# One of the 16 exponentials of each attention unit is moved from ScalarE to VectorE, and the expert work is rescheduled

### Which function is being tuned?

```python
xn = layernorm(x)
def wl_step(acc, wl):                      # 16 channels
    cpm, iw = wl                           # cos(phase) per channel and head, weight
    scores = einsum('bhqd,bhkd->bhqk', Q * m, K * m) * SCALE
    scores = scores * cos(KERR * scores * scores)
    attn = softmax(scores, axis=-1)
    return acc + einsum('bhqk,bhkd->bhqd', attn, V) * iw
x = x + (acc / 16) @ Wo + bo + experts(xn) # top-1 of 8 experts, capacity 640, relu
```

### Which lines change?

ScalarE now makes 15 exponentials per unit. VectorE makes the sixteenth, in four chunks of 128x1024, each by seven operations: one scales to base-2 exponent and mantissa bits and converts to integer, two split the bits, and four multiply two quadratic polynomials of the mantissa with the exponent. They are spread over steps 0 to 14 of a unit (`D_OPS_AT`). TensorE multiplies each chunk with V into a bank of its own; this last group is copied and turned in step 1 of the next unit (`LATE`), and the groups are regrouped as 3, 3, 3, 3, 3, 1 channels, so that GpSimd sums 9 and 7 channels where it summed 8 and 8. The turning of the row maxima shares the bank of the other transposes. The indirect transfers go four at a time, each behind a count of exponentials, and the experts move from units 4 to 11 to units 8 to 15.

```diff
+    DCOLS = 4 * SEQ
+    DCHUNKS = COLS // DCOLS
+    DOPS = 7
+    MANT = 2.0**23
+    LOG2E = float(np.log2(np.e))
+    FLOOR = -127.0 * MANT
+    QUAD = (-2.20121121, 14.14633, 2.04406053, 2.66350)
...
+    WA = W - 1
+    SPAN = (range(0, 9), range(9, W))
+    LONGER = max(len(span) for span in SPAN)
...
+        d_scaled = sb("d_scaled", [P, DCOLS], i32)
+        d_mantissa = sb("d_mantissa", [P, DCOLS])
+        d_out = [sb(f"d_out{i}", [P, DCOLS]) for i in range(2)]
 
...
-        banks = [ctx.enter_context(nc.psum_tensor(f"bank{i}", [P, BANK], f32)) for i in range(7)]
-        bank_b = ctx.enter_context(nc.psum_tensor("bank_b", [P, 2 * BANK], bf16))
+        banks = [ctx.enter_context(nc.psum_tensor(f"bank{i}", [P, BANK], f32)) for i in range(8)]
         pv_bank, tr_bank, sc_bank, x_bank = banks[0:2], banks[2], banks[3:5], banks[5:7]
+        d_bank = banks[7]
+        turned_max = tr_bank[:, 0:P // 2].bitcast(bf16)
 
...
+                    link(ins)
+                    nc.gpsimd.tensor_scalar(cd[:, :], cw[:, :].rearrange("p (u w) -> p u w", w=W)[:, :, WA], LOG2E * MANT, None, ALU.mult)
 
...
-            def pool_scatter(pool, c):
+            HALF_CH = CH // 2
+
+            def pool_scatter(pool, c, after=None):
 
                 if c == 0:
                     pool.wait_ge(index_ready, 3)
-                for t in range(c * CH, (c + 1) * CH):
+                for t in range(c * HALF_CH, (c + 1) * HALF_CH):
+                    if after is not None:
+                        pool.wait_ge(exp_done, after + 2 * (t % HALF_CH))
                     pool.indirect_dma_start(out=slots_dram, out_offset=bass.IndirectOffsetOnAxis(
...
+            def pool_gather(pool, c, after=None):
 
                 if c == 0:
                     pool.wait_ge(fc_out, 16 * (E + 1))
+                for t in range(c * HALF_CH, (c + 1) * HALF_CH):
+                    if after is not None:
+                        pool.wait_ge(exp_done, after + 2 * (t % HALF_CH))
+                    pool.indirect_dma_start(out=got[:, t, :], out_offset=None, in_=expert_dram,
+                                            in_offset=bass.IndirectOffsetOnAxis(ap=idx_gather[:, t:t + 1], axis=0)
+                                            ).then_inc(gathered[c // 2], 16)
+
+            def pool_combine(pool, c):
+
                 s = slice(c * CH, (c + 1) * CH)
-                got = region[:, :].rearrange("p (t d) -> p t d", d=D)
-                for t in range(c * CH, (c + 1) * CH):
-                    pool.indirect_dma_start(out=got[:, t, :], out_offset=None, in_=expert_dram,
-                                            in_offset=bass.IndirectOffsetOnAxis(ap=idx_gather[:, t:t + 1], axis=0)).then_inc(gathered[c], 16)
...
-            def pe_turn_max(pe, u):
+            def pe_turn_max(pe, u, before=0):
                 pe.wait_ge(split, 4 * u + 4)
                 pe.wait_ge(nm_copied, u + 1)
-                nc.tensor.transpose(bank_b[:, 0:P], nm_parts[:, :], identb[:, :]).then_inc(nm_turned, 1)
+                if before:
+                    pe.wait_ge(turned_copied, before + 1)
+                nc.tensor.transpose(turned_max, nm_parts[:, :], identb[:, :]).then_inc(nm_turned, 1)
 
...
+            def pe_products(pe, u, par, w):
+
+                q, n = GROUP_OF[w], u * WA + w
+                slot, bank = w - FIRST_OF[q], pv_bank[(u * (GROUPS - 1) + q) % 2]
                 opens, closes = slot == 0, w == LAST_OF[q]
                 pe.wait_ge(v_staged, u + 1)
-                pe.wait_ge(exp_done, u * W + w + 1)
+                pe.wait_ge(exp_done, n + 1)
                 if opens:
-                    pe.wait_ge(pv_copied, u * GROUPS + q + 1)
+                    pe.wait_ge(pv_copied, u * GROUPS + q + (1 if q >= 2 else 0))
                 for half in range(2):
                     for kt in range(QT):
                         for j in range(GR):
                             blk = (2 * j + half) * QT + kt
                             at = LEAD + blk * VC - slot * OC
                             ins = nc.tensor.matmul(bank[VC * j:VC * (j + 1), half * SEQ:(half + 1) * SEQ], Vst[par][:, at:at + VC],
-                                                   Pr[rr][:, blk * SEQ:(blk + 1) * SEQ], start=opens and half == 0 and kt == 0,
+                                                   Pr[n % RING][:, blk * SEQ:(blk + 1) * SEQ], start=opens and half == 0 and kt == 0,
                                                    stop=closes and half == 1 and kt == QT - 1)
                 ins.then_inc(pv_done, 1)
 
+            def pe_d_products(pe, u, par, c):
+
+                n, half, kt = u * DCHUNKS + c, c // QT, c % QT
+                pe.wait_ge(d_step, DOPS * (n + 1))
+                if c == 0:
+                    pe.wait_ge(pv_copied, u * GROUPS + 2)
+                for j in range(GR):
+                    at = LEAD + ((2 * j + half) * QT + kt) * VC
+                    ins = nc.tensor.matmul(d_bank[VC * j:VC * (j + 1), half * SEQ:(half + 1) * SEQ], Vst[par][:, at:at + VC],
+                                           d_out[n % 2][:, j * SEQ:(j + 1) * SEQ], start=c == 0, stop=c == DCHUNKS - 1)
+                ins.then_inc(d_multiplied, 1)
+
+            def dve_d_exp(dve, u, par, i):
+
+                c, op = divmod(i, DOPS)
+                n = u * DCHUNKS + c
+                r1, s1, r2, s2 = QUAD
+                made = DOPS * n
+                half, kt = c // QT, c % QT
+                out_ = d_out[n % 2]
+                if op == 0:
+                    if c == 0:
+                        dve.wait_ge(sc_read, scores_read(u))
+                    src = T[par][:, :].rearrange("p (j b k) -> p j b k", j=GR, k=SEQ)[:, :, half * QT + kt, :]
+                    ins = nc.vector.tensor_scalar(d_scaled[:, :].rearrange("p (j k) -> p j k", k=SEQ), src, cd[:, u:u + 1], FLOOR, ALU.mult, ALU.max)
+                elif op == 1:
+                    dve.wait_ge(d_step, made + 1)
+                    ins = nc.vector.tensor_scalar(d_mantissa[:, :].bitcast(i32), d_scaled[:, :], 0x007FFFFF, 0x3F800000,
+                                                  ALU.bitwise_and, ALU.bitwise_or)
+                elif op == 2:
+                    ins = nc.vector.tensor_scalar(d_scaled[:, :], d_scaled[:, :], 0x40000000, 0x7F800000,
+                                                  ALU.bitwise_xor, ALU.bitwise_and)
+                elif op == 3:
+                    dve.wait_ge(d_step, made + 2)
+                    if n >= 2:
+                        dve.wait_ge(d_multiplied, n - 1)
+                    ins = nc.vector.scalar_tensor_tensor(out_[:, :], d_mantissa[:, :], r1, d_mantissa[:, :], ALU.add, ALU.mult)
+                elif op == 4:
+                    ins = nc.vector.scalar_tensor_tensor(d_mantissa[:, :], d_mantissa[:, :], r2, d_mantissa[:, :], ALU.add, ALU.mult)
+                elif op == 5:
+                    dve.wait_ge(d_step, made + 4)
+                    ins = nc.vector.scalar_tensor_tensor(out_[:, :], out_[:, :], s1, d_scaled[:, :].bitcast(f32), ALU.add, ALU.mult)
+                else:
+                    dve.wait_ge(d_step, made + 6)
+                    ins = nc.vector.scalar_tensor_tensor(out_[:, :], d_mantissa[:, :], s2, out_[:, :], ALU.add, ALU.mult)
+                ins.then_inc(d_step, 1)
+
             def dve_products(dve, u, q):
 
-                dve.wait_ge(pv_done, u * W + LAST_OF[q] + 1 + 2)
+                if q == GROUPS - 1:
+                    dve.wait_ge(d_multiplied, (u + 1) * DCHUNKS)
+                    src = d_bank
+                else:
+                    dve.wait_ge(pv_done, u * WA + LAST_OF[q] + 1 + 2)
+                    src = pv_bank[(u * (GROUPS - 1) + q) % 2]
                 dve.wait_ge(turned, u * GROUPS + q + 1)
-                nc.vector.tensor_copy(pv_s[q % 2][:, :], pv_bank[q % 2][:, :]).then_inc(pv_copied, 1)
-
-            def pe_turn(pe, u, q):
+                nc.vector.tensor_copy(pv_s[q % 2][:, :], src[:, :]).then_inc(pv_copied, 1)
+
+            def pe_turn(pe, u, q, nm):
                 pe.wait_ge(pv_copied, u * GROUPS + q + 1 + 2)
                 pe.wait_ge(turned_copied, u * GROUPS + q + 1)
+                pe.wait_ge(nm_copied, min(nm, UNITS - 1) + 2)
                 for i in range(BANK // P):
                     ins = nc.tensor.transpose(tr_bank[:, i * P:(i + 1) * P], pv_s[q % 2][:, i * P:(i + 1) * P], ident[:, :])
                 ins.then_inc(turned, 1)
 
             def dve_turned(dve, u, q):
 
...
-            FIRST_OF = (0, 3, 6, 8, 11, 14)
-            LAST_OF = (2, 5, 7, 10, 13, 15)
+            FIRST_OF = (0, 3, 6, 9, 12, 15)
+            LAST_OF = (2, 5, 8, 11, 14, 15)
             GROUPS = len(FIRST_OF)
             GROUP_OF = tuple(sum(w > last for last in LAST_OF) for w in range(W))
-            TURN_AT = {min(last + 1, W - 1): q for q, last in enumerate(LAST_OF)}
+            TURN_AT = {last + 1: q for q, last in enumerate(LAST_OF[:-1])}
+            LATE = 1
 ```

(152 more changed lines are left out.)

3 lines of the change are left out of this document (1 added, 2 removed).

### Where does the old version spend its time?

One profiled execution on the slowest core, in us unless ns is written; L12 is line 12 of the kernel. 1 busy time (PEld: TensorE's weight loads), 2 busy tenths in 40 slices (PEclk: granted clock), 3 DMA queues, 4 the chain that ended last, 5 costly groups with the idle time before them and its releaser, 6 DMA issues. The chain is left out here.

```text
span 1938.1 us, 42813 instructions
## 1 busy us (share of the span) xinstructions
PE 1383.3 (71%) x18990; PEld 838.1 (43%) x18990; DVE 776.1 (40%) x1452; ACT 1866.0 (96%) x553; POOL 458.6 (24%) x513
## 2 busy tenths in 40 slices
PE   4786777888888888666666666666666666666665
PEld 2354444555555555344343434334334434343443
DVE  7445564444454444333333333333334333333222
ACT  3799998999999999999999999999999999999995
POOL 6122451221121122136722122122112112212111
PEclk8799998999999999999999999999999999999998
DMA  6000112111001100001100000000000000000001
GB/s 198 14 14 25 57 45 62 40 40 40 14 28 39 40 21 21 14 11 27 36 13 14 14 8 7 14 14 14 14 13 2 14 14 14 14 13 2 7 12 29
DMA packets 44985, 49.89 MB, mean 26 GB/s; under 512 B 6725, under 2 KB 37359, under 8 KB 44799
## 3 DMA queue, kind: packets, MB, share of 16 engines
q1 hardware_dynamic: 42463, 42.91, 7.2%
q0 software_dynamic: 2048, 4.20, 0.8%
q10 hardware_dynamic: 288, 0.00, 0.0%
HBM read 30.96 MB, written 15.73 MB: 24 GB/s over the span
## 5 line engine op out<-in xcount | busy, mean ns | idle before, releaser
L918 ACT ACTIVATE Pr<-T,cw 128x4096 f32<-128x4096 f32 x512 | 1843.6, 3695 | 9.5 <-PE bank L883 8.6
L883 PE MATMUL bank<-Pr,Vst 128*32 128x256 f32 x16384 | 993.6, 382 | 476.8 <-ACT Pr L918 295.8
L883 PEld LDWEIGHTS bank<-Pr,Vst 128*32 128x32 f32 x16384 | 576.9, 109 | 799.3 <-issue 615.1
L841 DVE COPY T<-bank 128x512 f32<-128x512 f32 x252 | 174.3, 692 | 504.8 <-PE bank L835 504.8
L924 POOL TENSOR_TENSOR gain<-rsum,iw_s 128x128 f32<-128x128 f32 x63 | 25.4, 403 | 1377.7 <-DVE rsum L914 1377.7
L825 DVE TENSOR_REDUCE negmax<-bank 128x2 f32<-128x512 f32 x256 | 165.1, 687 | 214.6 <-PE bank L819 214.2
L892 DVE COPY pv_s<-bank 128x512 f32<-128x512 f32 x192 | 131.4, 684 | 189.9 <-PE bank L883 189.8
L909 DVE COPY OT<-bank 128x432 f32<-128x432 f32 (+1 forms) x192 | 106.1, 552 | 120.5 <-PE bank L898 120.3
L898 PE MATMUL bank<-ident,pv_s 128*128 128x128 f32 x768 | 118.7, 277 | 24.3 <-DVE pv_s L892 24.3
L933 POOL TENSOR_TENSOR terms<-terms 128x512 f32<-128x512 f32 x126 | 128.2, 1017 | 9.9
L928 POOL TENSOR_TENSOR terms<-OT,gain 128x1024 f32<-128x1024 f32 x63 | 124.7, 1979 | 4.9
(11 more groups left out here) (168 smaller groups left out, 483.4 us busy)
## 6 DMA issues: line engine op xcount, KB each, us to landing
Ks<-qk_parts SPq DMA_DIRECT2D x31, 288.0 KB
Qs<-qk_parts SPq DMA_DIRECT2D x93, 96.0 KB
work<-in_L_ffn_w_dram SPq DMA_DIRECT2D x16, 256.0 KB, 3.9
qk_parts<-Pr SPq DMA_DIRECT2D x8, 384.0 KB, 2.9
qk_parts<-work SPq DMA_DIRECT2D x8, 384.0 KB, 3.2
dispatched<-T SPq DMA_DIRECT2D x5, 512.0 KB, 4.6
region<-dispatched SPq DMA_DIRECT2D x8, 320.0 KB, 3.8
expert_out<-work SPq DMA_DIRECT2D x8, 320.0 KB, 2.8
```

The costliest lines, as they stand in the source:

```text
L841: nc.vector.tensor_copy(T[par][:, ds(p * BANK, BANK)], sc_bank[rr][:, :]).then_inc(sc_read, 1)
L883: ins = nc.tensor.matmul(bank[VC * j:VC * (j + 1), half * SEQ:(half + 1) * SEQ], Vst[par][:, at:at + VC], Pr[rr][:, blk * SEQ:(blk + 1) * ...
L918: nc.scalar.activation(Pr[rr][:, :], T[par][:, :], ACT.Exp, scale=cw[:, ds(g, 1)]).then_inc(exp_done, 1)
```

### How fast was the old version?

| | |
|---|---|
| time, median of 3 | 1938.81 us (1938.71 to 1939.38) |
| the profiled execution | 1939.8 us, span 1938.1 us |
| ScalarE (ACT) busy | 1866.0 us, 96% |
| TensorE (PE) matmul busy | 1383.3 us, 71% |
| VectorE (DVE) busy | 776.1 us, 40% |
| GpSimd (POOL) busy | 458.6 us, 24% |
| granted TensorE clock | 0.99 on average |

### Faster or slower?

Run time went up by 5.3%.

The change made the kernel slower: 2041.67 us (2037.09 to 2043.78) against 1939.4 us of the kernel before, run beside it. The ratio is 1.0527, with a 95% interval of 1.0515 to 1.0538, so about 102 us were lost where 28 us of gain were forecast. The profiled execution took 2056.34 us, 15 us above the median, with a span of 2054.6 us.

The account below looks back on a forecast made before the run. ScalarE's exponentials were taken as the bound, with VectorE nearly full. Plain units gain 46 us; expert units lose 11, crowded first units 5, the tail 2: 28 us gained, 1911 us, range 1855 to 1965 us.

Parts of the forecast that it names:

- collisions: VectorE operations with two SBUF inputs lengthened by about one GpSimd operation, 1.98 us; some 4 us a unit added.
- ScalarE's exponentials: Back to back at 3.60 us each; taking one of 16 away leaves 54.0 us a unit, at most 115 us gained.
- plain units: 22 units without the experts: 55.5 us each, 46 us gained in all.
- VectorE's 28 operations: Added per unit: sixteen two-input ones at 1.22 us, twelve one-input ones at 0.7 us, together 28 us.
- one-input operations: Twelve of VectorE's added operations per unit, estimated at 0.7 us each for 1024 columns.
- The other side: One-input operations take 1.22 us or collisions double; VectorE needs 57 us plain, 63 us expert; near 1970 us; slower: chance 0.30.
- expert units: 8 units that also carry the experts: 59 us each, 11 us lost in all.
- crowded first units: The first units of the kernel, crowded with other work: some 5 us lost in all.

### Why was the prediction wrong?

**The main cause of the loss.** The four polynomial operations of each chunk have two inputs in SBUF, and so had GpSimd's weighting and additions, which run twice in every unit. When the two meet, one waits until the other's operation has ended: beside a weighting of 3.14 us, an operation of VectorE took 3.22 us in place of 1.22 us. With GpSimd's sum cut to a few columns, the kernel fell from 2041.67 to 1916.08 us; with GpSimd filling constants for about as long, and so reading nothing, it fell to 1925.72 us. So 116 to 126 us of the change's time are these collisions and what followed from them, more than the whole loss of 102 us; without them the change is 14 to 23 us faster than the kernel before. The rest, 82 us down to the 1834.3 us measured with VectorE's operations on 128 of 1024 columns, is VectorE's own time and what collisions remain, in the units that carry other work. The Trainium skill, page "SBUF — State Buffer", section "Who interferes with whom", says that a VectorE instruction with two SBUF inputs contends with a GpSimd instruction that reads SBUF, and not with one that only writes it. Here the runs agree on both: over all 512 such operations the mean was 1.47 us with GpSimd's sums and 1.22 us with its fills.

**What held.** ScalarE's exponentials cost 3.60 us each before, and 15 a unit are 54.0 us; with VectorE out of the way the plain units took just that. VectorE's 28 operations were put at 28 us a unit and took 28.9 us with GpSimd's sums short (924 us over 32 units). The one-input operations do run at about twice the rate: 0.75, 0.69 and 0.69 us for 1024 columns where the two-input ones take 1.22 us. The collisions were put at 4 us a unit. GpSimd's sums made 4.2 us (1058 less 924 us of VectorE's time over 32 units), and all lengthening together 5.0 us (1058 less 897 us, the 28 operations at their median times). The other side, as the prediction told it, was that the one-input operations take 1.22 us, or that collisions double; neither happened, and the kernel was slower still than the 1970 us named there.

**The step that failed: from VectorE's load to the unit's time.** The prediction added the collisions to a load and compared the sum with 54.0 us, with one or two us on top as the unit's time. By that, a plain unit with 53 us of VectorE's work, 20 us as before and 33 us for its 28 operations as measured, should just fit. It took 56.2 to 60.1 us. A collision isn't spread: it is one operation of 3.2 us in place of 1.2, next to GpSimd's sum, after which VectorE's copies for TensorE come late in a fixed order. TensorE then waits (242.6 us in all before VectorE's chunks), and ScalarE, with only two tiles between it and TensorE, waits 227.5 us. The 134 us of lengthening by GpSimd's sums cost 126 us of kernel time, nearly one for one, although VectorE was busy for only 89% of a stretch of the last ten units. (TensorE's granted clock was 0.925 with the collisions and 0.963 without, so the 126 us include whatever that difference is worth.) The forecast had 55.5 us for plain units. The last ten took 56.2 us, and the six that also hold GpSimd's gathers and combination, which were taken as plain, 60.1 us: 28 us of the miss.

**The expert units were mis-sized most.** Forecast 59 us, measured 67.4 us; eight of them cost 67 us of the miss. The durations of VectorE's operations there add up to 59 us (25.8 us as before and 33 us for the 28), more than ScalarE's 54, and TensorE, with 211 of 250 us busy before, had little slack to take up lateness. Yet VectorE had idle time, 18% in one such stretch, since each engine waited for the other in turn. With GpSimd's sums short these units took 58.9 us. That this is the forecast's number is luck, since the forecast had counted the collisions in. VectorE was then busy for 216 of 250 us, or 51 us a unit, less than ScalarE's 54.0 us, and the unit was still 4.9 us longer than ScalarE's part, with no engine full. With VectorE's operations on 128 columns they took 54.5 us, so TensorE alone didn't hold them up.

**The crowded first units.** They were given 5 us and lost 40. With the sums short they still took 63.0 us in the mean: here VectorE already had its copies, routing and splitting to do, and 21 us of the loss stay without the collisions. Which of these jobs costs them was not tried apart.

**What stays open.** The granted clock of TensorE fell from 0.99 to 0.925, and in the trace 53 of ScalarE's 77 waits for TensorE stand behind a product that took over 2.6 us where it takes 1.93 us at full clock, 71 us more in all. With half of each product with V left out the time stayed at 2041.31 us, but the clock fell to 0.75. With extra transposes for TensorE while it waits it rose to 2089.34 us, but these transposes themselves waited 127.7 us for VectorE. So nothing here shows that the clock cost time, but neither run gave TensorE a full clock beside a late VectorE; what that would be worth was not found.

### What carries over to other kernels?

Before moving work to VectorE, list which of its operations have two SBUF inputs, and what GpSimd reads at that time, and which run at the doubled rate, and what GpSimd does at all. Count each meeting as a block of up to GpSimd's operation, and, in a fixed order behind shallow buffers, count it in full on the path. A load just below the bound isn't a margin: with GpSimd's sums short, VectorE 84% busy was free of waits in plain units, and 86% busy in expert units, where TensorE was 87% busy, was not: they took 58.9 us against ScalarE's 54.0. Take the fullest units by themselves, since what is gained in plain units is capped by ScalarE's time, and what is lost in full ones is not.

### What did the runs show of the hardware?

- VectorE's two-input operation on 128x1024 took 1.20 to 1.23 us in the run with GpSimd's fills and up to 3.23 us beside GpSimd's weighting. It goes both ways: GpSimd's weighting of 1152 columns took up to 3.15 us, where it took 2.2 us beside VectorE's operations on 128 columns, and its 512-column addition took 1.89 us on average in the stretch from 1400 to 1800 us, where before it took 1.29 us.
- One-input operations on 32-bit integers, an AND and an OR at once, took 0.69 us for 1024 columns, and one from float32 to integer with a factor per partition and rows from four places 0.75 us. A fill by GpSimd, which reads nothing, could lengthen them: 23 beside one took 0.90 to 1.67 us.
- Halving TensorE's product work brought its granted clock from 0.925 to 0.754, and the median time changed by less than 0.1%.
